# A state-space scan in chunks of five positions, rebuilt in chunks of eight

## The chip, the cores and the metric

The kernel runs on one core of a Trainium2 chip. The metric is the device time of one execution in microseconds (us). The core's engines are PE (TensorE, matrix products into PSUM), DVE (VectorE), ACT (ScalarE), POOL (GpSimd) and SP (SyncE, which here only issues DMAs). They run side by side and wait for each other through semaphores.

## The reference, cut to what matters

Input `x` is (64, 750, 64). Three state-space layers run one after the other; after the first two the sequence is halved by averaging pairs of positions (750, 375, 187). Then come a GRU and a mixture of experts, which the change hardly touches.

```python
def _ssm_layer(x, A_log, Dp, W_dbc, W_dt, b_dt):
    A = -jnp.exp(A_log)
    dbc = jnp.einsum('ble,ce->blc', x, W_dbc)
    delta, Bm, Cm = jnp.split(dbc, [DT_RANK, DT_RANK + N_STATE], axis=-1)
    delta = jax.nn.softplus(jnp.einsum('blr,er->ble', delta, W_dt) + b_dt)
    dA = jnp.exp(delta[..., None] * A)
    dBx = (delta * x)[..., None] * Bm[:, :, None, :]
    # scan over l:  h = dA * h + dBx
    y = jnp.einsum('blen,bln->ble', hs, Cm)
    return y + Dp * x
```

A is broadcast over 64 channels e and 64 states n, so every position of every sequence needs 4096 exponentials, products and sums.

## The kernel before, in words

`ssm` holds the three layers, `tail` the rest. The 64 sequences are 32 pairs; a partition is one state n of one half of the sequences (2 x 64 = 128), and the free axes are position t, pair and channel e. A chunk is T=5 positions: 150, 75 and 38 chunks, 263 in all. Each engine runs the same `period(p)` for chunk p, unrolled over three chunks in a loop, and works ahead for later chunks in it. The order inside a period is written out by hand.

- ACT (L334 to L393): for each channel e an exponential of 128x160 (L382), from `psD` in PSUM into the state buffer `hb` of the next chunk; `hb` has three copies. Between them it makes softplus for two chunks ahead (L351 to L361), copies B and C out of PSUM, splits step sizes into three bf16 parts (L374, L377) and evacuates y (L393).
- PE: `delta_broadcast` (L466 to L473) spreads the step sizes over the 64 states as a matmul of the six bf16 rows in `row` with `sel`; `dx_broadcast` (L405 to L413) does the same with dx into `psX`. `y_group` (L475 to L487) multiplies the states by C, four column groups of the array at a time.
- DVE (L276 to L321), for each half position: `psX` times B (L288), then the sum into the state (L293). The step sizes and dx (L313, L315) and their bf16 remainders (L318, L321) are made between.
- POOL (L244 to L260): the product of decay and previous state, 128x1024, one for each half position.
- SP (L215 to L230): row copies `row<-d` (L203, six a chunk), stores of y (L212, ten a chunk), loads of x (L168), and from layer 1 on loads of the layer below (L185, L187).

Of the kernel before, what the change touches and what calls it, by code (L numbers as in the profile page):

```python
# [12 lines left out]
T = 5  # L13
COLS = T * PAIRS
SEQ = [750, 375, 187]
# [3 lines left out]
SLOTS = 2 * T  # L19
YROWS = 80  # L20
YT = 2 * COLS // YROWS
STEPS = HALF // 2
SPARE = slice(2 * COLS, 3 * COLS)

Z_STEP, B_STEP, C_STEP, P0_STEP, P1_STEP, TR_STEP = 2, 3, 1, 13, 17, 30
DX_STEPS = (0, 4, 7, 10, 13, 17, 20, 23, 26, 29)
Y_GROUPS = (3, 6, 9, 12, 15, 18, 21, 24)
RING = 3


def layer_of(g):
    return 2 if g >= FIRST[2] else 1 if g >= FIRST[1] else 0


def ssm(nc, io):

    ctx = ExitStack()
    with ctx:
# [6 lines left out]
        def sem(name):  # L45
            return ctx.enter_context(nc.semaphore(name))

        xT, AlogT, Dp, WT, Wr, Wdt, bdt, sel_d, id_d = (io[k] for k in ("xT", "AlogT", "D", "WT", "Wr", "Wdt", "bdt", "sel", "ident"))
        y_dram = [nc.dram_tensor(f"y{i}", [CHUNKS[i] * T, PAIRS, 128], FP32, kind="Internal").ap() for i in range(2)]
        y_dram.append(io["y2"])  # L50
        x_dram = [xT, nc.dram_tensor("x1", [CHUNKS[1], 128, COLS], FP32, kind="Internal").ap(), io["x2"]]


        hb = [sb(f"h{k}", [128, T, PAIRS, HALF]) for k in range(3)]
        row = [sb(f"row{k}", [128, 16, 2, COLS], BF16) for k in range(3)]
        cz = [sb(f"cz{k}", [128, PAIRS, 32]) for k in range(3)]
        xin = [sb(f"xin{k}", [128, COLS]) for k in range(3)]
        bt = [sb(f"bt{k}", [128, COLS]) for k in range(3)]
        zt = sb("zt", [128, COLS])
        rz = sb("rz", [128, COLS])  # L60
        dd = sb("dd", [128, 2, COLS])
        d3 = sb("d3", [128, 3, 2, COLS], BF16)
        ysb = sb("ysb", [128, 8, T * HALF])
        yld = sb("yld", [YROWS, YT, 128])
        xprev = sb("xprev", [128, 2, COLS])
        wbd = sb("wbd", [128, 3, 3, 128])
# [3 lines left out]
        wdt = sb("wdt", [128, 3])  # L70
        bd = sb("bd", [128, 3])
        sel = sb("sel", [128, 128], BF16)
        ident = sb("ident", [128, 128])

        psX = ps("psX", [128, 2, 32, PAIRS])
        psD = [ps(f"psD{k}", [128, 512]) for k in range(RING)]
        psC = ps("psC", [128, 512])

        S = {n: sem(n) for n in (
            "s_const s_wz s_wd s_wrep s_ea s_at s_xt0 s_xt1 s_xt2 s_yl s_xp s_tr s_xo s_xs s_xin s_x1s s_rb s_za s_rz s_zl s_bt s_dl s_dd s_p0 "
            "s_r1 s_bb s_p1 s_p2 s_row0 s_row1 s_row2 s_cp s_cz s_db s_exp s_dxb s_m s_u s_h s_c s_ev s_y0 s_y1 s_psz").split()}
        s_row = [S["s_row0"], S["s_row1"], S["s_row2"]]  # L90
        s_xt = [S["s_xt0"], S["s_xt1"], S["s_xt2"]]
        s_y = [S["s_y0"], S["s_y1"]]
        block = ctx.enter_context(nc.Block())
        N_CONST = 10

        turn = [0]

        def plan():

            out = [("one", p) for p in (-3, -2, -1, 0, 1)]  # L100
            for l in range(3):
                a, b = FIRST[l] + 2, FIRST[l] + CHUNKS[l] - 4
                if l == 2:
                    b -= 1
                n = (b - a + 1) // 3
                out.append(("loop", a, n))
                nxt = FIRST[l + 1] + 2 if l < 2 else TOTAL + 2
                out += [("one", p) for p in range(a + 3 * n, nxt)]
            return out

        def run(eng, period):


            def layers(p):
                return [layer_of(g) if 0 <= g < TOTAL else None for g in range(p - 1, p + 4)]
# [123 lines left out]
        def _(pool):  # L239
# [4 lines left out]
            def period(p, k, ls, p0):  # L244
                l = ls[1]
                if l is None:
                    return
# [876 lines left out]
```

## Time and profile before

| | us |
|---|---|
| median of 3 runs (8819.26 to 8822.33) | 8820.09 |
| the profiled execution | 8822.68 |
| its span, first to last instruction | 8820.9 |
| DVE busy | 7978.6 (90%) |
| PE busy | 7529.7 (85%) |
| ACT busy | 7433.9 (84%) |
| POOL busy | 6288.8 (71%) |

Busy time is the time in which at least one instruction of an engine ran. The times of matrix products are modelled at their ends, since products overlap. Idle time of an engine that does not set the end costs nothing.

### The profile page before, as it was taken

What the parts mean: (1) busy time and instruction counts of PE and PEld (TensorE: products, weight loads), DVE (VectorE), ACT (ScalarE), POOL (GpSimd) and SP (SyncE); (2) the same over time, 40 slices, a digit from 0 to 9 for tenths busy, and PEclk for the clock granted to TensorE, in tenths of its full rate; (3) what the DMA queues carried; (4) which work ended last, traced back from release to release, by engine and by line L of the source; (5) the groups of instructions that cost most, each with busy time, mean ns of one, the idle gap of its engine ahead of it and who ended that gap; (6) DMA issues with size and microseconds to landing.
All of it is one profiled execution on the core that took longest, in us unless ns stands there. A gap on an engine that the chain in (4) does not pass through costs nothing. (4 is left out here: it accounts for less than half of the span.)

```text
span 8820.9 us, 153763 instructions
## 1 busy us (share of the span) xinstructions
PE 7529.7 (85%) x35582; PEld 2412.9 (27%) x35582; DVE 7978.6 (90%) x7889; ACT 7433.9 (84%) x22265; POOL 6288.8 (71%) x2673
## 2 busy tenths in 40 slices
PE   7888888888888888888888888888888888859979
PEld 2222222222222222222222222222222222216645
DVE  7999999999999999999999999999999999963358
ACT  8999999999999999999988888888888888833322
POOL 6888888888888888888777777777777777730000
PEclk9999999999999999999999999999999999995569
DMA  0000000000000000000000000000000000010000
GB/s 17 14 15 15 14 15 15 14 15 15 14 15 15 14 15 15 14 15 15 21 24 25 24 26 24 24 25 26 24 24 26 25 24 24 24 35 0 0 0 15
DMA packets 341609, 159.55 MB, mean 18 GB/s; under 512 B 123746, under 2 KB 340997, under 8 KB 341126
## 3 DMA queue, kind: packets, MB, share of 16 engines
q1 hardware_dynamic: 341126, 155.26, 6.8%
q14 instruction: 442, 3.62, 0.1%
q8 instruction: 41, 0.67, 0.0%
HBM read 56.53 MB, written 33.95 MB: 10 GB/s over the span
## 5 line engine op out<-in xcount | busy, mean ns | idle before, releaser
L260 POOL TENSOR_TENSOR h<-h 128x1024 f32<-128x1024 f32 x2624 | 6246.5, 2385 | 1494.3 <-DVE h L293 1322.2
L382 ACT ACTIVATE h<-psD,at 128x160 f32<-128x160 f32 x16832 | 6210.5, 549 | 227.9 <-PE psD L472 141.7
L288 DVE TENSOR_TENSOR psX<-psX,bt 128x1024 f32<-128x1024 f32 x2630 | 3222.9, 1225 | 188.7 <-PE psX L411 177.4
L293 DVE TENSOR_TENSOR h<-h,psX 128x1024 f32<-128x1024 f32 x2630 | 3210.3, 1221 | 90.9 <-POOL h L257 0.4
L472 PE MATMUL psD<-row,sel 6*128 6x320 bf16 x8416 | 3018.3, 455 | 77.8 <-ACT h L382 45.2
L485 PE MATMUL psC<-h,cz 128*32 128x320 f32 x16832 | 2725.5, 741 | 8.1 <-DVE h L293 4.2
L411 PE MATMUL psX<-row,sel 6*128 6x512 bf16 x5260 | 1595.0, 603 | 865.2 <-DVE h L293 846.5
L472 PEld LDWEIGHTS psD<-row,sel 6*128 6x128 bf16 x8416 | 866.0, 107 | 2094.6 <-ACT h L382 1761.6
L393 ACT ACTIVATE ysb<-psC 128x320 f32<-128x320 f32 x2104 | 1098.6, 522 | 43.6 <-PE psC L485 29.1
L411 PEld LDWEIGHTS psX<-row,sel 6*128 6x128 bf16 x5260 | 270.9, 99 | 2523.0 <-DVE h L293 1604.3
L485 PEld LDWEIGHTS psC<-h,cz 128*32 128x32 f32 x16832 | 423.8, 140 | 830.0 <-ACT ysb L393 470.8
L315 DVE TENSOR_TENSOR dd<-dd,xin 128x160 f32<-128x160 f32 x263 | 613.5, 2333 | 9.0
L686 POOL TENSOR_TENSOR hT<-hx,hT 128x352 f32 (+1 forms) x17 | 15.7, 924 | 653.3 <-ACT hx L905 653.3
L446 PE MATMUL psD<-xin,wbd 128*128 128x160 f32 x526 | 237.1, 554 | 164.3 <-ACT xin L341 149.3
L756 DVE SCALAR_TENSOR_TENSOR nt<-rt,bank 64x64 f32<-64x64 f32 x187 | 39.8, 213 | 333.3 <-PE bank L1009 333.3
L341 ACT ACTIVATE xin<-xin 128x160 f32<-128x160 f32 x113 | 38.0, 336 | 291.1 <-DVE xin L305 291.1
L305 DVE TENSOR_TENSOR xin<-xprev 128x160 f32<-128x160 f32 x113 | 270.8, 2396 | 13.4
L891 ACT ACTIVATE rt<-bank 64x64 f32<-64x64 f32 x187 | 40.6, 217 | 261.5 <-PE bank L1008 261.5
L453 PE MATMUL psD<-xin,wbd 128*128 128x160 f32 x526 | 237.1, 555 | 0.5 <-ACT h L382 0.5
L448 PE MATMUL psD<-xin,wbd 128*128 128x160 f32 x526 | 236.9, 554 | 0.0
L693 POOL TENSOR_TENSOR hcp<-hT,xnT 128x512 f32 (+1 forms) x12 | 15.2, 1270 | 274.8 <-PE bank L1045 261.7
L923 ACT ACTIVATE he<-bank,eb 128x512 f32<-128x512 f32 x96 | 65.8, 687 | 164.1 <-PE bank L1030 164.1
(116 smaller groups left out, 4094.7 us busy)
## 6 DMA issues: line engine op xcount, KB each, us to landing
row<-d SPq DMA_DIRECT2D x1578, 40.0 KB
y<-ysb SPq DMA_DIRECT2D x2630, 8.0 KB
yld<-y SPq DMA_DIRECT2D x112, 160.0 KB, 2.4
xin<-xT_in SPq DMA_DIRECT2D x150, 80.0 KB, 1.8
xprev<-xT_in SPq DMA_DIRECT2D x75, 160.0 KB, 2.5
x<-xin SPq DMA_DIRECT2D x113, 80.0 KB, 2.2
xprev<-x SPq DMA_DIRECT2D x37, 160.0 KB, 2.6
out<-ob SPq DMA_DIRECT2D x12, 256.0 KB, 2.3
```

What stands on the lines that cost most here:

```text
L260: nc.gpsimd.tensor_tensor(now, now, before, ALU.mult).then_inc(S["s_u"], 1)
L288: nc.vector.tensor_tensor(psX[:, s % 2], psX[:, s % 2], b_t, ALU.mult).then_inc(S["s_m"], 1)
L293: nc.vector.tensor_tensor(now, now, psX[:, s % 2].rearrange("p e n -> p n e"), ALU.add).then_inc(S["s_h"], 1)
L305: nc.vector.tensor_tensor(xin[k][:].rearrange("p (t n) -> p t n", t=T), pairs[:, 0:2 * T:2, :], pairs[:, 1:2 * T:2, :], ALU.add).then_inc( ...
L315: nc.vector.tensor_tensor(dd[:, 1, :], dd[:, 0, :], xin[kx][:], ALU.mult).then_inc(S["s_dd"], 1)
L382: nc.scalar.activation(hb[ke][:, :, :, e], psD[ring(ke, i)][:, (e % 2) * COLS:(e % 2 + 1) * COLS].rearrange("p (t n) -> p t n", t=T), ACT. ...
L393: nc.scalar.activation(ysb[:, g, :], psC[:, 0:T * HALF], ACT.Copy).then_inc(S["s_ev"], 1)
L411: last = nc.tensor.matmul(psX[:, s % 2, 16 * q:16 * q + 16, :], sel[r, :], row[k][r, :, 1, t * PAIRS:(t + 1) * PAIRS], start=True, stop=True)
L446: nc.tensor.matmul(psD[ring(ke, i)][:, SPARE], wbd[:, l2, 0, :], xin[kx][:], start=True, stop=True).then_inc(S["s_rb"], 1)
L453: nc.tensor.matmul(psD[ring(ke, i)][:, SPARE], wbd[:, ls[1], 2, :], xin[k][:], start=True, stop=True).then_inc(S["s_cp"], 1)
L472: nc.tensor.matmul(psD[ring(k, ep)][:, 0:2 * COLS], sel[r, :], row[k][r, 2 * (ep % 8):2 * (ep % 8) + 2, 0, :], start=True, stop=True).then ...
L485: last = nc.tensor.matmul(psC[32 * j:32 * j + 32, 0:T * HALF], cz[k][:, 4 * g + j, :], hb[k][:, :, 4 * g + j, :], start=True, stop=True)
```

## The change

T goes from 5 to 8, which makes 94, 47 and 24 chunks (165). The state buffer has two copies. The step sizes are stored to DRAM (`store_delta`) and read back, each row by 64 partitions at once, into the state buffer (`fill`); the exponential runs in place there. dx goes to DRAM too and comes back as rows for a matrix product (`load_dxd`): dx times B is made by PE as four products over 32 rows each (`b_matmul`), in fp32, straight into `psX` and `psY`, so that DVE's product with B goes. Of each position, 16 pairs' decay product is made by DVE (`mult_y`) and twice 8 pairs' by POOL, which first waits for DVE's. y is accumulated over four positions in `psO`. x is averaged between layers by matrix products (`X`). The diff's new code, cut to its core; the `period` functions stand in the order SP, then the loops of POOL, DVE, ACT (over e) and PE:

```diff
-T = 5
+T = 8
+T4 = 4
...
+            def fill(c, c0, t):
+                at_c, there = snap(sp, c), snap(sp, c * 16 + 16)
+                if c0 >= 2:
+                    y_done = snap(sp, c * T + (t + 1 - 2 * T))
+                if t == 0:
+                    sp.wait_ge(S["s_dlw"], there)
+                    sp.wait_ge(S["s_dxw"], there)
+                    sp.nop(nofuse=True)
+                if c0 >= 2:
+                    sp.wait_ge(S["s_yt"], y_done)
+                for b in range(2):
+                    sp.dma_start(hb[c0 % 2][64 * b:64 * b + 64, t, :, :].rearrange("k p e -> k (p e)"),
+                                 d_dram[bass.ds(at_c, 1), t // T4, b, t % T4, :].broadcast_to([64, STATE])).then_inc(s_bc[c0 % 2], 16)
...
+                for r in range(8):
+                    src = dx_dram[bass.ds(at_c, 1), T4 * s:T4 * s + T4, 4 * r:4 * r + 4, :].rearrange("c t q (b e) -> (c q b) t e", b=2)
+                    sp.dma_start(dxd[s][r:128:16, :, r, :], src).then_inc(s_dxd[s], 16)
...
+            def period(p, p0):
+                for t in range(T):
+                    if t == 0:
+                        if l[1] is not None:
+                            fill(p + 1, p0 + 1, T - 1)
+                        if l[0] is not None:
+                            load_dxd(p, p0, 1)
+                        if l[-1] is not None:
+                            store_y(p - 1, p0 - 1, 1)
+                        if l[4]:
+                            load_y(p + 4, p0 + 4, l[4])
+                    elif l[2] is not None:
+                        fill(p + 2, p0 + 2, t - 1)
+                    if t == 2 and l[2] is not None:
+                        load_xz(p + 2, p0 + 2, l[2])
+                    if t == 4 and l[1] is not None:
+                        load_dxd(p + 1, p0 + 1, 0)
+                    if t == 5 and l[3] is not None:
+                        store_delta(p + 3, p0 + 3)
+                    if t == 5 and l[0] is not None:
+                        store_y(p, p0, 0)
+                    if t == 7:
+                        if l[4] == 0:
+                            load_xa(p + 4, p0 + 4)
+                        if l[4]:
+                            store_x(p + 4, p0 + 4, l[4])
...
+                for t in range(T):
+                    if t == 0:
+                        pool.wait_ge(S["s_exp"], p + 1)
+                    for x in range(2):
+                        now = hb[k][:, t, x:PAIRS:4, :]
+                        before = hb[k][:, t - 1, x:PAIRS:4, :] if t else hb[1 - k][:, T - 1, x:PAIRS:4, :]
+                        if x == 0:
+                            pool.wait_ge(S["s_my"], p * T + (t + 1))
...
+                            wait(pool, s_hx[x], p * T + (t), p0 * T + (t))
+                            nc.gpsimd.tensor_tensor(now, now, before, ALU.mult).then_inc(s_mx[x], 1)
...
+                for t in range(T):
+                    if here:
+                        mult_y(p, p0, k, t)
+                    if t == 0 and layer_of(p0 - 1) is not None:
+                        add_x(p - 1, p0 - 1, 1 - k, T - 1, 1)
+                    if here:
+                        if t:
+                            add_x(p, p0, k, t - 1, 1)
+                        add_y(p, p0, k, t)
+                        add_x(p, p0, k, t, 0)
+                    if t == 4 and layer_of(p0 + 3) is not None:
+                        delta(p + 3, p0 + 3)
...
+                if l[-1] is not None:
+                    evac_y(p - 1, p0 - 1, 1)
+                if l[0] is not None:
+                    evac_b(p, p0, 1)
+                for e in range(HALF):
+                    if l[1] is not None:
+                        if e == 0:
+                            kx = (p0 + 1) % 2
+                            act.wait_ge(s_bc[kx], turn(p + 1, p0 + 1, 256))
+                        a = hb[(p0 + 1) % 2][:, :, :, e]
+                        ins = nc.scalar.activation(a, a, ACT.Exp, scale=at[:, l[1], e:e + 1])
+                        if e == HALF - 1:
+                            ins.then_inc(S["s_exp"], 1)
...
+            def b_matmul(out, t, q):
+                r = slice(32 * q, 32 * q + 32)
+                return nc.tensor.matmul(out, bst[t // T4][r, t % T4, :], dxd[t // T4][r, t % T4, :, :].rearrange("k r e -> k (r e)"), start=True, stop=True)
...
+            def y(p, p0, k, t):
...
+                for g in range(8):
+                    for j in range(4):
+                        i = 8 * j + g
+                        at_c = (t4 * PAIRS + i) * 8
+                        if i == PAIRS - 1 and (t < T - 1 or layer_of(p0 + 1) is not None):
+                            pe.wait_ge(s_mx[1], p * T + (t + 2))
+                        last = nc.tensor.matmul(psO[32 * j:32 * j + 32, g * HALF:(g + 1) * HALF], cz[s][:, at_c:at_c + 32], hb[k][:, t, i, :],
+                                                start=(t4 == 0 and g == 0), stop=(t4 == 3 and g == 7))
+                last.then_inc(S["s_yt"], 1)
...
+                for t in range(T):
+                    if t == 0 and l[-1] is not None:
+                        y(p - 1, p0 - 1, 1 - k, T - 1)
+                    if t and l[0] is not None:
+                        y(p, p0, k, t - 1)
+                    if l[1] is not None:
+                        B(p + 1, p0 + 1, l[1], t)
+                    if t == 1 and l[0] is not None:
+                        C(p, p0, l[0], 1)
+                    if t == 2 and l[3] is not None:
+                        Z(p + 3, p0 + 3, l[3])
+                    if t == 5 and l[1] is not None:
+                        C(p + 1, p0 + 1, l[1], 0)
+                    if t == 6 and l[4]:
+                        X(p + 4, p0 + 4, l[4])
+                    if l[0] is not None:
+                        b_x(p, p0, t, 1)
+                    if t < T - 1 and l[0] is not None:
+                        b_y(p, p0, t + 1)
+                        b_x(p, p0, t + 1, 0)
```

In `tail`, y comes in by four DMAs a group instead of one or two, and its transposition is a product with a permutation matrix.

## Rows read from the trace of the kernel before

**Rows 1.** The page, part 1: busy time and instructions of each engine.
```profile
PE 7529.7 (85%) x35582; PEld 2412.9 (27%) x35582; DVE 7978.6 (90%) x7889; ACT 7433.9 (84%) x22265; POOL 6288.8 (71%) x2673
```
**Rows 2.** Stretches: us busy (x) of PE, PEld, DVE, ACT, POOL; clock, DMA, GB/s.
```profile
30.00:3000.00 2970.00, 2565.08 (x12483) 714.04 (x12482) 2789.87 (x2464) 2792.97 (x8361) 2436.66 (x1026) 1.00 0.06 15
...
7820.00:8821.00 1001.00, 830.77 (x3044) 525.38 (x3044) 516.05 (x1344) 305.32 (x847) 32.78 (x35) 0.67 0.04 10
...
8599.70:8603.10 3.40, 3.40 (x11) 1.77 (x10) 1.52 (x3) 0.69 (x1) 0.00 (x0) 0.50 0.00 0
8603.10:8606.50 3.40, 3.40 (x16) 1.66 (x15) 2.72 (x5) 0.69 (x1) 0.00 (x0) 0.99 0.00 0
```
**Rows 3.** Groups by line: engine, operation, shapes, count, busy us, mean ns, idle before.
```profile
L260 POOL TENSOR_TENSOR h<-h 128x1024 f32<-128x1024 f32 x2624 | 6246.5, 2385 | 1494.3 <-DVE h L293 1322.2 <-ACT h L382 124.3
L382 ACT ACTIVATE h<-psD,at 128x160 f32<-128x160 f32 x16832 | 6210.5, 549 | 227.9 <-PE psD L472 141.7
L288 DVE TENSOR_TENSOR psX<-psX,bt 128x1024 f32<-128x1024 f32 x2630 | 3222.9, 1225 | 188.7 <-PE psX L411 177.4
L293 DVE TENSOR_TENSOR h<-h,psX 128x1024 f32<-128x1024 f32 x2630 | 3210.3, 1221 | 90.9 <-POOL h L257 0.4
...
L341 ACT ACTIVATE xin<-xin 128x160 f32<-128x160 f32 x113 | 38.0, 336 | 291.1 <-DVE xin L305 291.1
...
L693 POOL TENSOR_TENSOR hcp<-hT,xnT 128x512 f32 (+1 forms) x12 | 15.2, 1270 | 274.8 <-PE bank L1045 261.7 <-DVE xnT L732 13.1
L846 ACT ACTIVATE sq<-xnT 128x512 f32 (+1 forms) x24 | 15.1, 629 | 83.3 <-DVE xnT L724 83.3
```
**Rows 4.** Timeline of DVE and POOL from 4003 us: start, us, instruction.
```profile
4003.79 2.35 DVE L315 TENSOR_TENSOR dd<-dd,xin 128x160 f32<-128x160 f32 x1
...
4003.60 2.35 POOL L260 TENSOR_TENSOR h<-h 128x1024 f32<-128x1024 f32 x1 [0.18 <-DVE h L293]
```
**Rows 5.** Timeline of ACT from 4001 us.
```profile
4001.18 2.15 ACT L382 ACTIVATE h<-psD,at 128x160 f32<-128x160 f32 x6
4002.98 0.62 ACT L393 ACTIVATE ysb<-psC 128x320 f32<-128x320 f32 x1
```
**Rows 6.** Timeline of PE in the scan, at 4001 and 7726 us.
```profile
4001.56 1.29 PE L485 MATMUL psC<-h,cz 128*32 128x320 f32 x8
4002.79 0.61 PE L411 MATMUL psX<-row,sel 6*128 6x512 bf16 x2
...
7726.69 0.90 PE L448 MATMUL psD<-xin,wbd 128*128 128x160 f32 x2
```
**Rows 7.** Timeline of PE in the tail, from 8599 us.
```profile
8600.89 0.60 PE L1043 MATMUL bank<-eb2r,one 3*128 3x512 bf16 x1
8601.42 1.97 PE L1045 MATMUL bank<-ew,he 128*128 128x128 f32 x8
...
8604.19 0.38 PE L1043 MATMUL bank<-eb2r,one 3*128 3x512 bf16 x1
```
**Rows 8.** Timeline of SP's DMA issues, at 4011 and 7830 us.
```profile
4011.77 3.52 SPq L203 DMA_DIRECT2D row<-d  x6
4015.60 8.34 SPq L212 DMA_DIRECT2D y<-ysb  x10
4024.28 0.34 SPq L168 DMA_DIRECT2D xin<-xT_in  x1
...
7829.97 7.62 SPq L622 DMA_DIRECT2D ew<-ew_in  x1
```
**Rows 9.** Table by stretches at the tail's large load: last two columns DMA share, GB/s.
```profile
7830.00:7835.00 5.00, 0.00 (x0) 0.00 (x0) 0.00 (x0) 0.00 (x0) 0.00 (x0) 1.00 0.90 259
7835.00:7840.00 5.00, 0.00 (x0) 0.00 (x0) 0.00 (x0) 0.00 (x0) 0.00 (x0) 1.00 1.14 361
```
**Rows 10.** DMA issues: KB each, median us from issue to landing.
```profile
xin<-xT_in SPq DMA_DIRECT2D x150, 80.0 KB, 1.8
...
out<-ob SPq DMA_DIRECT2D x12, 256.0 KB, 2.3
```

More of the change, by code:

```diff
@@ L67, in ssm @@
+        ysb = [sb(f"ysb{s}", [128, 512]) for s in range(2)]
+        ynat = sb("ynat", [128, 4, 128])
+        xprev = sb("xprev", [128, 2, COLS])
+        wz = sb("wz", [128, 3, 128])
+        wbc = sb("wbc", [128, 3, 2, 128])
+        brow = sb("brow", [1, 3, 128])
+        one = sb("one", [1, 128])
+        wdtb = sb("wdtb", [128, 3, HALF])
         wr = sb("wr", [128, 3])
@@ L123, in run @@
                     with eng.Fori(0, n) as i:
[L124 to L126 removed]
+                        for j in range(2):
+                            period(i * 2 + (a + j), a + j)
         def wait(eng, s, value, least):
@@ new lines, in B @@
+            def B(c, c0, l, t):
+                s, t4, k = t // T4, t % T4, c0 % 2
+                if t == 0:
+                    pe.wait_ge(s_xz[k], turn(c, c0, 48))
+                if t4 == 0:
+                    wait(pe, S["s_Be"], c * 2 + (s), c0 * 2 + (s))
+                for q in range(4):
+                    last = nc.tensor.matmul(psB[32 * q:32 * q + 32, t4 * 128:(t4 + 1) * 128], xz[k][:, t, :, q:PAIRS:4].rearrange("k v r -> k (v r)"), wbc[:, l, 0, :], start=True, stop=True)
+                if t4 == 3:
+                    last.then_inc(S["s_B"], 1)
@@ new lines, in X @@
+            def X(c, c0, l):
+                n = c - FIRST[1]
+                pe.wait_ge(S["s_yl"], (n + 1) * 64)
+                pe.wait_ge(S["s_xp"], (n + 1) * 16)
+                if layer_of(c0 - LEAD + 1) is not None:
+                    pe.wait_ge(S["s_cz"], (c - LEAD + 1) * 4 + 2)
+                pairs = xprev[:].rearrange("k v (t n) -> k (v t) n", n=PAIRS)
+                for v in range(2):
+                    nc.tensor.matmul(psW[:, 0:COLS], dg[:, l - 1, :], pairs[:, v:2 * T:2, :], start=(v == 0), stop=False)
+                for u in range(4):
+                    last = nc.tensor.matmul(psW[:, u * 64:(u + 1) * 64], ynat[:, u, :], pm[:], start=False, stop=(u == 3))
+                last.then_inc(S["s_xn"], 1)
@@ new lines, in period @@
+            def period(p, p0):
+                l = {d: layer_of(p0 + d) for d in range(-1, LEAD + 1)}
+                k = p0 % 2
+                for t in range(T):
[18 more added lines that the diff above has]
+                        b_x(p, p0, t + 1, 0)
+                    if t == T - 1 and l[1] is not None:
+                        b_y(p + 1, p0 + 1, 0)
+                        b_x(p + 1, p0 + 1, 0, 0)
```

633 lines of the change are left out of this document (290 added, 343 removed).

## The prediction

> **What bounds the kernel now.** I read first the page's busy shares: no engine is idle, DVE leads with 90%, PE and ACT follow with 85% and 84% [rows 1]. That is an average, so the table by stretches comes next. The scan over the three layers ends near 7820 us, the rest (GRU and experts) takes 1001 us and is hardly touched by the change [rows 2]. In layer 0 DVE is busy 2790 of 2970 us and ACT 2793 [rows 2]. So the scan is bound by DVE, with ACT level with it. Its 263 chunks of five positions (150, 75 and 38) share some 7780 us, 29.6 us each. In one DVE does ten products of 1.225 us and ten sums of 1.221 us, 24.5 us [rows 3], and the four small steps on dd. One of these takes 2.35 us for 160 columns, because POOL started a product 0.19 us before it, and it ended only when POOL's had [rows 4]: two operands in SBUF cannot be read by DVE while POOL reads its own.
>
> **PE's clock, which the table of stretches does not show.** It prints 1.00 for the scan [rows 2]. But a bf16 matmul of 512 columns takes 0.60 us there [rows 6], as one of the same width does in the tail where 0.50 was granted, and not 0.38 us as it does where 0.99 was [rows 2, 7]. I take the scan to run at the lower level (1.2 GHz). Before the tail's clock rises, matmuls of 128 rows stand there one behind another [rows 7].
>
> **What the change takes away.** Per position DVE did four passes of 1.22 us (4.9 us). After it does one product and one sum of 1024 columns and two sums of 512 (half of 1.22 and a fixed part: 0.69 us each), 3.8 us [rows 3]; PE's broadcasts of the step sizes go, and the exponentials are 64 x 165 = 10560 instructions of 256 columns instead of 16832 of 160 [rows 3]. The chunks of eight positions are 94, 47 and 24; the sum below is made per chunk.
>
> **The scan of one chunk.** POOL waits for DVE's product (s_my), and DVE's next product waits for POOL's reading to end. So a position costs one product, 1.22 us, then two POOL products of 512 columns, 1.27 us each [rows 3], and two signals, say 0.1 us: 3.86 us, within which DVE's other 2.6 us lie. Eight make 30.9 us. PE must finish its outer products in the same time. Two matmuls in different row groups start together: L411's pair takes 0.61 us, where two in turn would need 0.43 us more for the second's 512 columns at 1.2 GHz [rows 6]; four column groups run together as well, since eight records of y take 1.29 us, two rounds of 0.53 us and a drain (an fp32 matmul shows as two records, each of two cycles a column) [rows 6]. So I count the four outer products as one: two rounds of 1024 cycles, 1.71 us at the lower level and 0.85 at the upper. y (eight groups of four, 64 columns where the row had 320) is 1.71 or 0.86 us, B 0.43 or 0.21. From the end of POOL's second product the chain runs over the last matmul of y, B, the outer product and the sum of 512 columns to the next such product: at the upper level about 0.3+0.3+1.0+0.7+1.3 = 3.6 us, below 3.86. With C, Z and the layers' X between, 35 us a chunk. Each step has some 4 us of matmuls with all rows in use and few waits between, denser than anything in the scan before, so I take the upper level for most of it.
>
> **ACT and the fill, one behind the other.** This is what I expect to end last. Chunk c+2's last row of step sizes may only be written when y of chunk c, position 7, is done; its last matmul waits for POOL's second product of chunk c+1's first position. From the moment chunk c+1's exponentials are done: DVE's product 1.22, POOL's two 2.54, the last y 0.4, signals 0.2; then SP issues two transfers, 0.83 us each with their address arithmetic, as y's rows go (ten in 8.34 us) [rows 8]; a MB lands. 80 KB land in 1.8 us, 256 KB in 2.3 [rows 10], and a long load from DRAM ran at 361 GB/s [rows 9], so 1.05 MB costs about 2.9 + 1.6 = 4.5 us. In all 10.6 us in which ACT has nothing but the two evacuations at its turn's start. Then 64 exponentials. Now six follow each other in 1.80 us, start to start 0.30 us for 160 columns [rows 5]. For 256 the bounds are 0.30 (nothing grows) and 0.48 (all grows); two SBUF rows of 160 and 512 columns, 336 and 629 ns, give 0.83 ns a column, so 0.38 [rows 3]; the source is now SBUF and read in strides, which no row shows, so I take 0.41, 26.2 us. The other ACT work in that stretch (two evacuations of 512 columns, four of C, four of the softplus) is 4.4 us, an estimate: ten by some 0.44 us each, between a row of 320 columns (0.62, of which it holds ACT half a us) and one of 160 (0.34) [rows 3, 5]. A chunk then costs 10.6 + 26.2 + 4.4 = 41.2 us, six more than the scan.
> The Trainium skill (VectorE: DVE Perf Modes, section on the TRN2 errata) says that ScalarE pays a fixed 224 cycles for an SBUF source against 172 for PSUM. By it an exponential in place would cost (224+256)/1.2 = 400 ns, an estimate, the chunk 40.6 us and the forecast 8040 us; this case's 0.30 us for 160 columns from PSUM is a little above the page's 0.28.
>
> **SP's queue, level with it.** Each DMA holds SP: 0.34 us for 128 partitions, 0.6 for 64 or fewer, and 0.2 more where addresses are computed [rows 8]. Now a chunk costs SP 12.3 us. After: sixteen fills (0.82 each, 13.1), sixteen gathers of dx rows (0.85, 13.6), eight stores of y (6.6), the step sizes' stores (1.4), four loads of x (2.7), and waits and address steps (3.0): 40.4 us. In layers 1 and 2 five loads of the layer below and a store of x replace one load: 44.8 us. Nothing hides that: fills and stores stand in one queue, and what is late there is the next chunk's last fill. So layer 0 goes by ACT's chain, 41.2 us, and the others by SP, 44.8 us. DMA itself has room: 8.4 MB a chunk are 23 us at 361 GB/s and 32 at 259 [rows 9].
>
> **Sum.** Constants, first fill and first exponentials about 80 us (an estimate: eight fills at 4.5 us, the 26 us of exponentials and some 18 us of loads and softplus ahead of them). 94 x 41.2 = 3873; 70 x 44.8 = 3136; the last chunk's scan and stores 45; the tail 1001. Span 8135, and the profiled run's own 8822.68 lies 1.8 us over its span and 2.6 over the median of 8820.09, so about 8137 us, 7.8% less. The change breaks even at (8821 - 80 - 45 - 1001)/164 = 46.9 us a chunk.
>
> **Rivals.**
> *PE stays at the lower level* (slower). Speaks for it: the whole scan ran there, 7.8 ms long [rows 2, 6, 7], and at every chunk's end PE has some six idle us. Then a position is y 1.71 (up to 2.5 if weight loads of 32 columns are not hidden), B 0.43, outer product 1.71 and its drain 0.2, DVE's sum 0.7, signals 0.3: 5.0 to 5.9 us. With C, Z and X (a whole fp32 matmul pair takes 0.90 us [rows 6]) the scan is 45 to 52 us in layer 0 and 49 to 55 in the others, over ACT's 41.2; at 48.5 and 51.5 the time is 9290 us. It decides from 46.9 us. Against it: the dense stretch in each step, as in the tail before the rise. Chance 0.16.
> *SP's transfers cost more than their rows* (slower or near). 46 DMAs a chunk (51 in layers 1 and 2); at 1.0 us each with 2 us of waits that is 48 and 53 us, and 9350 us; at 0.93 it is 8800. For it: a load issued behind 3 MB held SP for 7.62 us [rows 8], so a full queue stalls the issuer, and fills are 1 MB. Against: the fills use 60% of the rate seen. Chance 0.13.
> *Cheaper instructions* (faster still). If an exponential stays at 0.30 us and a DMA costs SP 0.65, ACT's chain is 34 us and SP's 33 and 37; the scan and X on PE set 35.5 and 38 us: 7125 us. Halfway lies 7600. Chance 0.20.
> *The fill is slow* (slower). 64 partitions read the same 8 KB at the same time, which no row shows. It decides below 8.4 MB / 46.9 us = 179 GB/s, half of [rows 9]; at 130 GB/s a chunk is 65 us and the time 11800 us. Chance 0.04. The Trainium skill (DMA: Bandwidth & Descriptors, Latency and other measured facts) reports copies falling from 207 to 103 GB/s where the partitions' streams lie at the same HBM channel; by that a MB takes 10 us. No row here shows it.
> *It doesn't do what it says*: fp32 outer products of four row groups run in turn, since the rows show bf16 pairs only. 6.8 us a position at the lower level, 3.4 at the upper: 75 or 43 us a chunk. Chance 0.04.
>
> **How the numbers follow.** My case, 0.43, covers 7850 to 8400 us: exponentials of 0.38 to 0.46 us, a chunk of 39.5 to 45.5. The range of 7350 to 9150 takes in half of the faster case and the lower halves of PE's and SP's. A measurement of this kernel tells 0.2% from no change. Slower by more holds 0.16, 0.04, most of the last and half of SP's case: 0.28; within 0.2% 0.02; faster 0.70.
>
> **What would show it.** DVE's product of two SBUF operands never overlapping POOL's; start to start 0.41 us between exponentials; ACT idle some 5 us or more at each chunk's start, ended by the fill; SP's DMA pitch 0.83 us with little waiting; a 0.38 against 0.60 us reading of equal matmuls for PE's level; some 200 GB/s in the scan's stretches where 15 stood. I am wrong if the scan's positions take over 5 us, if SP is never idle, or if a fill lands in over 8 us.

## The result: 31% slower, and the profile after

The changed kernel takes 11538.1 us (median of four, 11533.77 to 11541.08) where the kernel before takes 8819.67: a ratio of 1.308, with a 95% interval of 1.306 to 1.310. The forecast was 8137 us and its range ended at 9150.

The page's busy shares of the changed kernel, to be laid beside [rows 1]:

```profile
PE 6446.6 (56%) x111854; PEld 3806.0 (33%) x111854; DVE 5376.9 (47%) x6963; ACT 8944.6 (78%) x13460; POOL 3402.9 (30%) x2686
```

DVE and POOL lost what the prediction took from them: DVE went from 90% to 47%. ACT grew, from 7434 to 8945 us, though it makes 10560 exponentials where it made 16832 (PE's weight loads grew too, but overlap its products). The groups by line say which of its instructions (the columns are those of [rows 3]):

```profile
L438 ACT ACTIVATE h<-h,at 128x256 f32<-128x256 f32 x10560 | 7910.9, 839 | 1066.7 <-DMA h<-dl 1058.4
L307 POOL TENSOR_TENSOR h<-h 128x512 f32<-128x512 f32 x2634 | 3358.8, 1281 | 7025.5 <-DVE h L337 3704.0
L343 DVE TENSOR_TENSOR h<-h,psX 128x512 f32<-128x512 f32 x2640 | 1803.3, 683 | 3910.2 <-PE psX L466 3909.9
L337 DVE TENSOR_TENSOR h<-h 128x1024 f32<-128x1024 f32 x1317 | 1639.6, 1245 | 1150.8 <-ACT h L438 1150.8
```

DVE's product (1.245 us), its half sum (0.683) and POOL's product (1.281) cost what was predicted. An exponential lasts 839 ns. ACT's timeline over one chunk (start, us, instruction, count, and in brackets the idle time before it and what ended it):

```profile
4010.34 14.10 ACT L438 ACTIVATE h<-h,at 128x256 f32<-128x256 f32 x19
4028.88 0.60 ACT L390 ACTIVATE ysb<-psO 128x512 f32<-128x512 f32 x1 [4.44 <-PE psO L499]
4029.37 0.59 ACT L396 ACTIVATE bst<-psB 128x512 f32<-128x512 f32 x1
4035.84 3.78 ACT L438 ACTIVATE h<-h,at 128x256 f32<-128x256 f32 x5 [5.88 <-DMA h<-dl]
...
4099.22 3.00 ACT L438 ACTIVATE h<-h,at 128x256 f32<-128x256 f32 x4 [6.38 <-DMA h<-dl]
```

Nineteen exponentials take 14.10 us, so one starts (14.10 - 0.84)/18 = 0.74 us after the other; over all chunks the median is 0.73. The chunk is 4099.22 - 4035.84 = 63.4 us, and its shape is the predicted one: exponentials, a stretch between two turns of ACT (a turn is the run of one chunk's 64 exponentials) in which ACT waits for the last y and for the fill (4024.4 to 4035.8, 11.4 us; 12.0 in the mean), and 4.5 us of other work.

So the difference is in the main one term. From the end of one turn to the end of the next, layer 0's chunk is 63.1 us instead of 41.2, the others' 63.4 instead of 44.8: 94 x 21.9 + 70 x 18.6 = 3361 us. The first turn ends at 115 us where the forecast had 80, 35 us more. Behind the last turn stand 1046 us, as forecast (45 + 1001). Together that is 3396 us of the 3401 between forecast and measurement. The exponentials alone, 64 x (0.73 - 0.41) = 20.5 us a chunk, are nearly all of layer 0's part; in the other layers, whose forecast held 3.6 us for SP's queue that did not come, they are more than the difference.

### The profile page after: what moved, and what is told of

It is laid out like the page before. It is cut to its first block and busy times, and to the rows that moved or that the text cites. A ratio compares the mean times of both kernels' runs of the same rounds, so it can differ in the third digit from the quotient of the medians.

```text
span 11532.0 us, 291751 instructions
## 1 busy us (share of the span) xinstructions
PE 6446.6 (56%) x111854; PEld 3806.0 (33%) x111854; DVE 5376.9 (47%) x6963; ACT 8944.6 (78%) x13460; POOL 3402.9 (30%) x2686
## 3 DMA queue, kind: packets, MB, share of 16 engines
q8 instruction: 1052, 17.24, 0.7%
## 5 line engine op out<-in xcount | busy, mean ns | idle before, releaser
L438 ACT ACTIVATE h<-h,at 128x256 f32<-128x256 f32 x10560 | 7910.9, 839 | 1066.7 <-DMA h<-dl 1058.4
L307 POOL TENSOR_TENSOR h<-h 128x512 f32<-128x512 f32 x2634 | 3358.8, 1281 | 7025.5 <-DVE h L337 3704.0
L499 PE MATMUL psO<-h,cz 128*32 128x64 f32 x84480 | 2276.4, 268 | 2706.5 <-DVE h L343 2187.8
L343 DVE TENSOR_TENSOR h<-h,psX 128x512 f32<-128x512 f32 x2640 | 1803.3, 683 | 3910.2 <-PE psX L466 3909.9
L499 PEld LDWEIGHTS psO<-h,cz 128*32 128x32 f32 x84480 | 1902.6, 141 | 4344.8 <-issue 4080.5
L337 DVE TENSOR_TENSOR h<-h 128x1024 f32<-128x1024 f32 x1317 | 1639.6, 1245 | 1150.8 <-ACT h L438 1150.8
L466 PE MATMUL psX<-dxd,bst 32*128 32x512 f32 x5280 | 2101.4, 870 | 0.0
L466 PE MATMUL psY<-dxd,bst 32*128 32x512 f32 x5280 | 2072.4, 871 | 0.0
L510 PE MATMUL psB<-wbc,xz 128*32 128x128 f32 x10560 | 810.4, 373 | 2128.9 <-ACT bst L396 2120.3
L349 DVE TENSOR_TENSOR h<-h,psY 128x1024 f32<-128x1024 f32 x1320 | 1601.8, 1214 | 0.1
```

Source lines behind the costliest of these rows:

```text
L307: nc.gpsimd.tensor_tensor(now, now, before, ALU.mult).then_inc(s_mx[x], 1)
L337: nc.vector.tensor_tensor(now, now, before, ALU.mult).then_inc(S["s_my"], 1)
L343: nc.vector.tensor_tensor(now, now, psX[x][:].rearrange("k (r e) -> k r e", e=HALF), ALU.add).then_inc(s_hx[x], 1)
L349: nc.vector.tensor_tensor(now, now, psY[:].rearrange("k q (r e) -> k r q e", e=HALF), ALU.add).then_inc(S["s_hy"], 1)
L438: ins = nc.scalar.activation(a, a, ACT.Exp, scale=at[:, l[1], e:e + 1])
L466: return nc.tensor.matmul(out, bst[t // T4][r, t % T4, :], dxd[t // T4][r, t % T4, :, :].rearrange("k r e -> k (r e)"), start=True, stop=True)
```

## The experiments

A time with a ratio beside it, and that of e12_whole, is the median of four runs; the others are of one run.

**One instruction at a time.** 

> A kernel of its own that holds only single instructions (the scan and the tail are left out; the output is zeros): twelve exponentials in a row of each form, with every other engine and the DMA queues still, then two of the forms again while broadcast fills run, then a few forms of DVE and PE. In the changed kernel an exponential follows the one before after 0.73 us for 256 columns, where 0.41 was predicted. Theory S (an SBUF source read with a step of 256 bytes is the cost): in place at that step 0.72 us; 256 adjacent columns in place 0.40; adjacent source to strided target 0.40; strided source to adjacent target 0.72; PSUM source to strided target 0.38. Rival I (reading and writing the same place): adjacent columns in place 0.72 as well, and strided source to another tile 0.40. Rival B (steps that are a multiple of 64 columns): steps of 63 and 65 columns 0.40. Rival L (load from DMA and the other engines): 0.40 at the kernel's step while all is quiet, 0.72 beside the fills. By the Trainium skill (SBUF - State Buffer, section on the two sides, the note on 16-byte cachelines), which holds that at least two reads must fall in one 16-byte line, a step of two columns costs nothing and a step of four or more pays. No row here shows it yet.

ACT's timeline, twelve exponentials a row. In order: in place with a step of 64 columns (the kernel's form); adjacent in place; adjacent source to strided target; strided source to adjacent target; PSUM to strided target; in place with steps of 2, 3, 4, 8, 16, 32, 63 and 65 columns; 160 columns with a step of 64; 512 adjacent; pairs of adjacent columns; runs of 32; and beside the fills the first two once more.

```profile
50.61 8.70 ACT L145 ACTIVATE h<-h,at 128x256 f32<-128x256 f32 x12 [48.60 <-DMA out<-z]
59.35 4.89 ACT L149 ACTIVATE h<-h,at 128x256 f32<-128x256 f32 x12
64.27 6.15 ACT L153 ACTIVATE h<-w,at 128x256 f32<-128x256 f32 x12
70.45 7.47 ACT L157 ACTIVATE w<-h,at 128x256 f32<-128x256 f32 x12
77.95 5.77 ACT L161 ACTIVATE h<-pa,at 128x256 f32<-128x256 f32 x12
83.76 5.01 ACT L165 ACTIVATE h<-h,at 128x256 f32<-128x256 f32 x12
88.80 6.35 ACT L169 ACTIVATE h<-h,at 128x256 f32<-128x256 f32 x12
95.18 7.68 ACT L173 ACTIVATE h<-h,at 128x256 f32<-128x256 f32 x12
...
126.73 8.01 ACT L189 ACTIVATE h<-h,at 128x256 f32<-128x256 f32 x12
134.78 7.98 ACT L193 ACTIVATE h<-h,at 128x256 f32<-128x256 f32 x12
142.79 6.15 ACT L197 ACTIVATE h<-h,at 128x160 f32<-128x160 f32 x12
148.97 7.45 ACT L201 ACTIVATE h<-h,at 128x512 f32<-128x512 f32 x12
156.45 5.31 ACT L205 ACTIVATE h<-h,at 128x256 f32<-128x256 f32 x12
161.80 4.89 ACT L209 ACTIVATE h<-h,at 128x256 f32<-128x256 f32 x12
173.68 8.70 ACT L214 ACTIVATE h<-h,at 128x256 f32<-128x256 f32 x12 [7.00 <-DMA g<-dl]
182.42 4.89 ACT L218 ACTIVATE h<-h,at 128x256 f32<-128x256 f32 x12
```

A row less the last one's length, over eleven, is the distance of two starts. The kernel's form costs 0.72 us with every other engine and the DMA queues still, and 0.72 beside the fills: rival L falls. Adjacent in place is 0.40: rival I falls. Steps of 63 and 65 columns are 0.66: rival B falls. A strided source adds 0.22 us (0.62), a strided target 0.10 (0.50), both together 0.32. So theory S holds for the larger part, and the target has a share that it did not give it. A step of two columns costs nothing (0.41), of three 0.52, of four 0.63. Runs of 32 are as good as adjacent (0.40). Strided, 96 more columns cost 0.21 us, 2.2 ns a column; adjacent it is 0.21 us for 256, 0.83 ns.

The Trainium skill (SBUF — State Buffer, the note on 16-byte cachelines in the section "SBUF: two separate sides") says that two accesses must fall in one 16-byte line to hide the memory's latency. By that rule a step of two columns is free and a step of four pays, and the trace agrees: 0.41 against 0.63 us. The note's figure of four fp32 columns for a free stride, read as a step of four, does not fit the 0.63, and the rule does not give the rise from 0.63 to 0.72 at longer steps.

**The same exponentials on adjacent columns.** 

> The changed kernel with the same 64 exponentials of 256 columns a chunk, each on 256 adjacent columns instead of one channel's (so with one channel's scale on all channels of these columns). Theory S: an exponential takes 0.40 us from start to start, ACT's chain falls from 63.3 to 12.0 + 25.6 + 4.5 = 42 us a chunk, and the time to 11538 - 165 x 64 x 0.33 = about 8050 us, near the prediction. Rival I or L (cost stays with the instruction whatever its pattern): 0.73 us and 11500 us. Rival PE (the next bound is PE, still half the time at the lower level: 48 us a chunk): the exponentials are cheap, but the time stops near 9200 us.

```diff
-                        a = hb[(p0 + 1) % 2][:, :, :, e]
+                        a = hb[(p0 + 1) % 2][:].rearrange("k t p e -> k (t p e)")[:, 256 * e:256 * e + 256]
```

9631 us, 1.090 times the kernel before (1.088 to 1.093). ACT's timeline:

```profile
4001.90 7.69 ACT L438 ACTIVATE h<-h,at 128x256 f32<-128x256 f32 x19
...
4024.01 2.10 ACT L438 ACTIVATE h<-h,at 128x256 f32<-128x256 f32 x5 [8.45 <-DMA h<-dl]
```

Nineteen exponentials take 7.69 us where they took 14.10: they are down to 0.40 us each, so rivals I and L fall in the whole kernel too. That gave back 1907 us; but theory S expected 8050 us, and rival PE's 9200 was passed as well. ACT's turn fell to 33 us in layer 0, and the stretch between two turns grew from 12.0 to 18.4. Something else now sets 51.6 us a chunk there.

**Almost no exponentials.** 

> The changed kernel with its exponentials made by eight instructions of 2048 adjacent columns a chunk instead of 64 of 256 (one channel's scale on all channels). ACT then needs some 15 us for them and its chain 12 + 15 + 4.5 = 32 us a chunk, so the bound below it shows. If the prediction's scan is right (PE at the upper level, 35 us a chunk; SP 34 us by the rows of the changed kernel): about 165 x 35 + 1170 = 6950 us. If PE stays at the lower level: 48 us a chunk and 9100 us. If SP is the bound at the predicted 40 to 45 us: 7900 us.

9523 us, 50.8 us a chunk in layer 0: ACT is out of it. Neither of the two lower forecasts came, and the highest, PE at the lower level (9100), was passed by 4.6%. PE's timeline shows a chunk's start (x counts records, two for an fp32 matmul):

```profile
3999.64 1.10 PE L467 MATMUL psX<-dxd,bst 32*128 32x512 f32 x2
...
4005.53 1.07 PE L500 MATMUL psO<-h,cz 128*32 128x64 f32 x30 [4.77 <-issue]
4009.95 1.23 PE L500 MATMUL psO<-h,cz 128*32 128x64 f32 x34 [3.35 <-issue]
...
4012.97 2.04 PE L467 MATMUL psX<-dxd,bst 32*128 32x512 f32 x2
```

In the middle of one y PE stands 4.77 and 3.35 us for nothing that the profile names ("issue"). The DMA records of 4000.5 to 4010 us hold three instruction fetches of 16 KB, which begin at 4000.8, 4001.3 and 4007.4 and last 2.0, 2.1 and 1.1 us: each pause outlasts the fetches in it. After such a pause the outer products take 2.04 us instead of 1.10, and the table by stretches (engines' busy us, then the granted clock) has 0.50 there:

```profile
4010.00:4020.00 10.00, 6.74 (x123) 3.90 (x122) 3.55 (x4) 2.60 (x3) 2.55 (x2) 0.50 0.51 112
...
4040.00:4050.00 10.00, 5.92 (x166) 3.38 (x162) 8.13 (x10) 6.20 (x5) 5.93 (x5) 1.00 0.71 160
```

In layer 0 the shortest time of each of the eight positions sums to 34.5 us, against the 35 forecast for the scan. That is a sum of best cases: the shortest whole chunk there took 43.4 us.

**Fewer instructions on PE.** 

> The kernel with adjacent exponentials (e2_contig) and y made by a quarter of the matmuls: one of 256 columns over four neighbouring pairs in place of four of 64, with C laid out so that the rows for each pair stand apart; the columns that PE streams are the same, its records per chunk fall from 678 to about 290. Theory F (instruction fetch): in e2_contig and e3_eight PE stands still 6 to 7 us a chunk in gaps in which a 16 KB instruction fetch ends (6.5 such fetches a chunk; the kernel before has almost none), and behind each gap its clock is at the lower level. With fewer instructions the fetches fall to about 2.8 a chunk, the gaps below 3 us, and the chunk from 51.6 to 42 to 45 us, where ACT's chain sets it: 8100 to 8600 us. Rival C (the clock alone: PE's stream has too many waits to keep the upper level, whatever is fetched): the chunk stays at 49 us or more, 9300 us or more.

```diff
-                for g in range(8):
+                for g in range(2):
                     for j in range(4):
-                        i = 8 * j + g
+                        i = 8 * j + 4 * g
...
-                        last = nc.tensor.matmul(psO[32 * j:32 * j + 32, g * HALF:(g + 1) * HALF], cz[s][:, at_c:at_c + 32], hb[k][:, t, i, :],
+                        last = nc.tensor.matmul(psO[32 * j:32 * j + 32, g * 256:(g + 1) * 256], cz[s][:, at_c:at_c + 32], hb[k][:, t, i:i + 4, :].rearrange("k p e -> k (p e)"),
```

9074 us (1.029; 1.027 to 1.031), between the two forecasts. Beside what is shown, C's copy and the stores of y follow the new order. The page's lines for instruction fetches (queue, packets, MB, share), first of e2_contig, then of this kernel:

```profile
q8 instruction: 1052, 17.24, 0.9%
```
```profile
q8 instruction: 67, 1.10, 0.1%
```

The kernel before has 41 packets there. From 1000 to 4000 us, inside layer 0, e2_contig has 378 fetches (6.5 a chunk), and PE's waits that end with "issue" sum to 391 us (6.7 a chunk); the largest group of them (total, times, longest):

```profile
PE psO L499 <- issue: 312.8, 129, 6.4
```

In the same stretch of this kernel there is neither a fetch nor such a wait. The mean granted clock rose from 0.71 to 0.83, and layer 0's chunk fell from 51.6 to 47.1 us. Theory F holds for 4.5 us a chunk, not for the 6.6 to 9.6 that it gave. Over all 165 chunks the 557 us saved are 3.4 us each. A fetch's own record lasts 1.07 us in the mean in the kernel before, which has no fills, and 1.32 in e2_contig; why PE stands longer than that was not tried.

**Only that, in the changed kernel.** 

> The changed kernel with only y's merged matmuls, the exponentials as they were (one channel, a step of 256 bytes). If the strided exponentials alone set the changed kernel's chunk (12.0 + 46.7 + 4.6 = 63.3 us), fewer PE instructions shorten only the stretch between two turns of ACT, which y's end is part of, by 1 to 3 us: 11050 to 11400 us. If PE's fetches are a second cause beside the exponentials, that stretch falls below 8 us and the time below 10900 us.

11498 us: 40 us less than the changed kernel, where 140 to 490 were expected. Under the strided exponentials PE's pauses cost next to nothing.

**ACT's order.** 

> e4_merged with three of ACT's small steps at other places among its exponentials: the copy of B for the next chunk's first half after exponential 14 instead of 34, the copy of y after 26 instead of 38, the copy of C after 50 instead of 44. In e4_merged fetches are rare (0.6 a chunk) and the chunk is still 46 to 48 us: PE stands 5.9 us in the middle of the chunk before its product for B, which waits for that copy, which stands behind 34 exponentials that began late because ACT waited 8.2 us for the fill; then PE's clock is low for two positions. Theory O (ACT's order): without that wait the chunk falls to ACT's own chain of 12 + 25.6 + 4.5 = 42 us, the time to 8100 to 8350 us. Rival C (PE's clock, whatever is waited for): 46 us or more, 8950 us or more.

```diff
-                    if e == 34 and l[1] is not None:
+                    if e == 14 and l[1] is not None:
                         evac_b(p + 1, p0 + 1, 0)
-                    if e == 38 and l[0] is not None:
+                    if e == 26 and l[0] is not None:
                         evac_y(p, p0, 0)
```

9064 us, as before it, which is rival C's range and not theory O's. The wait moved: ACT now stands 4.0 us at the copy of B until PE has read the old one.

```profile
4034.30 0.60 ACT L397 ACTIVATE bst<-psB 128x512 f32<-128x512 f32 x1 [3.99 <-PE psY L467]
```

**A layout in which each channel keeps its own scale.** 

> A version with each channel's own scale: the state is kept as (position, channel, pair), so that an exponential reads and writes runs of 32 adjacent columns; step sizes are turned by two products with the identity and two copies a chunk, and go to DRAM in that order with 128-byte pieces (one DMA more a chunk); merged y and the order of ACT as in e6_early. By theory S of e1_probe its exponentials cost 0.40 us as adjacent ones do, and the chunk is that of e6_early plus at most 1 us: 8150 to 8500 us, below the kernel before (8820 us). If POOL or DVE pays for runs of 32 and 64 bytes (not seen for DVE in e1_probe, not tried for POOL) or PE for its moving columns in pieces of 16 bytes: 9000 us or more.

```diff
-        hb = [sb(f"h{k}", [128, T, PAIRS, HALF]) for k in range(2)]
+        hb = [sb(f"h{k}", [128, T, HALF, PAIRS]) for k in range(2)]
...
-                        a = hb[(p0 + 1) % 2][:].rearrange("k t p e -> k (t p e)")[:, 256 * e:256 * e + 256]
+                        a = hb[(p0 + 1) % 2][:, :, e, :]
```

9159 us (1.038): the layout costs 1% beside e6_early. DVE and POOL pay nothing for it (POOL's 512 columns 1.26 us, 1.28 in e6_early), nor does PE for pieces of four columns (fourteen records of y 1.06 us in both). The expected 8500 did not come; ACT's order is that of e6_early, with its wait at the copy.

**The order between the two.** 

> e7_layout with ACT's small steps between the two earlier orders: the copy of B after exponential 24, of y after 34, of C after 48. In e6_early and e7_layout the copy after 14 came too soon: ACT stood 4.0 us there until PE had read B's first half (fourth position), and PE 3.3 us for y's copy. Theory O, corrected (the copy must fall neither before the fourth position is read nor after the fifth needs it): no wait of over 2 us there, the chunk is ACT's chain of 42 us and the first positions at PE's lower level hidden in it: 44 us or less in layer 0, 8300 to 8600 us. Rival C (the first three positions of each chunk run at PE's lower level, 6.2 us each instead of 4.4, behind the pause of PE while the fill lands and the exponentials end, and set the chunk whatever ACT's order): 46 us or more, 8950 us or more.

The copies stand after exponentials 24, 34 and 48. 8977 us (1.018; 1.016 to 1.020), 45.9 us a chunk in layer 0 and 51 in the others. Theory O's 44 us did not come; by the number this is rival C's case (46 us or more, 8950 us or more), which the next run was made to test. But ACT's wait for the fill has grown:

```profile
4002.32 0.59 ACT L417 ACTIVATE bst<-psB 128x512 f32<-128x512 f32 x1
4013.04 1.31 ACT L459 ACTIVATE h<-h,at 128x256 f32<-128x256 f32 x3 [10.13 <-DMA h<-dl]
```

**PE kept busy.** 

> e8_order with eight matmuls of 256 columns more at the start of each chunk on PE, whose results nobody reads; they stand in the stretch in which PE waits for the last exponentials. Rival C: PE then keeps the upper level into the first positions (granted clock near 1.0 there instead of 0.5), these take 4.4 us instead of 6.2, and the chunk is 4 to 6 us shorter than in e8_order, 8100 to 8400 us. Theory O: the chunk is ACT's chain, so the same as e8_order within 1 us. If the added matmuls only stand in the way of y's last group, it is 1 to 3 us longer.

```diff
+            def warm(c, c0):
+                pe.wait_ge(S["s_cz"], c * 4 + 2)
...
+                for i in range(8):
+                    nc.tensor.matmul(psW[:, 256:512], ident[:], wbc[:].rearrange("k l v n -> k (l v n)")[:, 0:256], start=True, stop=True)
```

9048 us (1.026), 70 us more: 0.4 us a chunk, 0.6 in layer 0, less than the third forecast's 1 to 3. The added products take 3.72 us in front of y's last group. They could not raise PE's level there, because it was already up. A chunk's first ten us in e8_order (granted clock, DMA share and GB/s last), and the added products here:

```profile
4042.30:4047.30 5.00, 3.45 (x34) 1.28 (x31) 4.44 (x5) 0.43 (x1) 2.48 (x2) 1.00 1.02 227
4047.30:4052.30 5.00, 3.21 (x40) 1.50 (x40) 3.08 (x5) 0.66 (x2) 2.51 (x2) 1.00 1.06 207
```
```profile
4051.11 3.72 PE L561 MATMUL psW<-wbc,ident 128*128 128x256 f32 x16
```

Over layer 0 the granted clock of e8_order is 0.93 or more in each of the three stretches of 5 us behind ACT's last exponential. So the trace of e8_order itself speaks against rival C, and PE's level at the start of a chunk is not what remains.

**Half the bytes of the fill.** 

> e8_order with half of every fill: the step sizes go to 32 of each 64 states only (4.2 MB a chunk instead of 8.4); the other states keep what they hold and get a scale of 0, so a decay of 1. Instructions and waits are the same. Theory D (DMA is the next bound): in e1_probe the fills, alone on the chip, ran at 219 GB/s, so 8.4 MB are 38 us of a chunk of 46, and the last fill lands 9 to 10 us after its issue because others stand before it; with half the bytes it lands in some 5 us, and the chunk falls to 42 us in layer 0 (8300 us or less). Rival P (the order of the positions on PE, DVE and ACT sets the chunk): 45 us or more, 8850 us or more.

```diff
-                    sp.dma_start(hb[c0 % 2][64 * b:64 * b + 64, t, :, :].rearrange("k p e -> k (p e)"),
-                                 d_dram[bass.ds(at_c, 1), b, t, :].broadcast_to([64, STATE])).then_inc(s_bc[c0 % 2], 16)
+                    sp.dma_start(hb[c0 % 2][64 * b:64 * b + 32, t, :, :].rearrange("k p e -> k (p e)"),
+                                 d_dram[bass.ds(at_c, 1), b, t, :].broadcast_to([32, STATE])).then_inc(s_bc[c0 % 2], 16)
```

7859 us, 41 us a chunk in all layers. Theory D holds: with the same instructions, bytes made the difference. The fill's line among the DMA issues (KB each, median us to landing), in e8_order and here:

```profile
h<-dl SPq DMA_DIRECT2D x2640, 512.0 KB, 9.8
```
```profile
h<-dl SPq DMA_DIRECT2D x2640, 256.0 KB, 3.9
```

**The same halving in the changed kernel.** 

> The changed kernel with the same half fills. If only the last fill's landing (6.8 us at the median) reaches the path, and the exponentials do not depend on the traffic, the stretch between ACT's turns falls from 12.0 by 2.4 us and the turn of 51 us stays: 11538 - 165 x 2.4 = about 11140 us. If the traffic is what makes the exponentials slow: they fall below 0.73 us, and the time falls below 10500 us.

11076 us: the stretch between ACT's turns falls by 3.1 us, from 12.0 to 8.9, and the exponentials stay at 843 ns each. The fill was a second, smaller term of the changed kernel, some 460 us by this.

**One transfer for both halves.** 

> e8_order with each position's fill as one transfer to all 128 partitions instead of two of 64 one behind the other; the bytes are the same, the issues half. In e1_probe, with the chip otherwise still, the fills ran at 219 GB/s, in e8_order at no more, while the load of 128 partitions in the tail of the kernel before ran at 361. Theory W (64 partitions are only half of the way into SBUF; the Trainium skill, SBUF - State Buffer, section on the DMA port swizzle, gives 8 of 16 ports to partitions 0 to 63): the fills go at 340 GB/s or more, a MB lands 2 us sooner, and the chunk falls as with half the bytes in e10_half (7859 us): 7850 to 8200 us, which beats the kernel before. Rival H (64 readers of one DRAM row are the limit): 219 GB/s as before, and only SP's saved issues show: 8800 us or more.

```diff
-                for b in range(2):
-                    sp.dma_start(hb[c0 % 2][64 * b:64 * b + 64, t, :, :].rearrange("k p e -> k (p e)"),
-                                 d_dram[bass.ds(at_c, 1), b, t, :].broadcast_to([64, STATE])).then_inc(s_bc[c0 % 2], 16)
+                src = d_dram[bass.ds(at_c, 1), :, t, :].rearrange("c b f -> (c b) f").unsqueeze(1).broadcast_to([2, 64, STATE])
+                sp.dma_start(hb[c0 % 2][:, t, :, :].rearrange("k e p -> k (e p)"), src).then_inc(s_bc[c0 % 2], 16)
```

28166 us. The page has the DMA queue at 14.7% of 16 engines over the whole span and 56 GB/s, about two engines' worth, for a transfer whose source has an outer count of two. It says nothing of W or H, except that a packet of 8 KB takes 0.31 us there and 0.59 in e8_order (means over 168960 packets of the trace): a packet is not slow by itself.

**The halves on alternate partitions.** 

> e8_order with the two halves of the sequences on alternate partitions (state n of half b on partition 2n+b instead of 64b+n), so that each fill of 64 partitions is spread over all 128; transfers, bytes and issues are those of e8_order, and C is copied with a scale of 0 or 1 per partition. In e12_whole the single transfer went by two of the 16 DMA engines alone (56 GB/s over the span), but each 8 KB packet took 0.31 us instead of 0.59: an engine by itself is not slow. Theory W (64 neighbouring partitions are half of the way into SBUF): with all partitions in reach a packet takes 0.3 to 0.4 us beside 15 others, the fills go at 330 GB/s or more, and the time falls to 7850 to 8200 us (e10_half, half the bytes: 7859). Rival H (64 readers of one DRAM row): packets stay near 0.59 us and the time within 1% of e8_order's 8977 us.

```diff
-                const(at[h, :, :], io["AlogT"].rearrange("l n e -> n l e"))
+                const(at[b:128:2, :, :], io["AlogT"].rearrange("l n e -> n l e"))
...
-                    sp.dma_start(hb[c0 % 2][64 * b:64 * b + 64, t, :, :].rearrange("k p e -> k (p e)"),
+                    sp.dma_start(hb[c0 % 2][b:128:2, t, :, :].rearrange("k p e -> k (p e)"),
```

8027 us, 0.9095 times the kernel before (0.908 to 0.911). Theory W holds; rival H falls, since the readers of one row are as many as before. A packet of 8 KB is down to 0.37 us. The queue's share of the engines' time, in e8_order and here, for the same 1584 MB, and the fill's landing:

```profile
q1 hardware_dynamic: 928428, 1583.60, 81.9%
```
```profile
q1 hardware_dynamic: 928188, 1583.80, 59.2%
h<-dl SPq DMA_DIRECT2D x2640, 512.0 KB, 5.4
```

The fills alone had shown the limit in e1_probe, with the DMA share at its full (last columns: DMA share and GB/s):

```profile
175.00:205.00 30.00, 0.00 (x0) 0.00 (x0) 17.18 (x15) 12.28 (x23) 0.00 (x0) 1.00 1.02 221
```

The Trainium skill (SBUF — State Buffer, "Door 1: The DMA port swizzle") gives partitions 0 to 63 eight of 16 ports of 27.2 GB/s each, an estimate of 218 GB/s for such a transfer. The 219 to 221 GB/s of the probe agree, and so does the gain on alternate partitions.

**And that alone.** 

> The changed kernel with the same alternate partitions and nothing else. Theory W: the last fill lands some 2 us sooner, as with half the bytes in e11_half_alone (11076 us), and the exponentials stay: 11050 to 11250 us. Rival H: 11500 us or more.

11087 us, as with half the bytes. The exponentials (841 ns) hold the rest.

## Why the prediction was wrong

The step that failed stands in the part on ACT and the fill: "For 256 the bounds are 0.30 (nothing grows) and 0.48 (all grows)", and then "read in strides, which no row shows, so I take 0.41". The unknown was named and then priced at 0.03 us above a row of adjacent columns. The measured 0.73 lies outside both bounds, because they let only the number of columns grow. [rows 3, 5] hold no strided read from SBUF: the exponentials before read PSUM and only wrote with a step of 64 columns. With nothing near, the upper end belonged at a multiple, and from 0.50 us on (46.9 - 15 us of the rest, over 64) the change loses: this was the rival on the slower side, and it was missing. The 400 ns that the prediction takes from the Trainium skill (VectorE: DVE Perf Modes, section on the TRN2 errata) agree with adjacent columns in e1_probe (0.40 us), and the stride comes on top. (Its 8040 us takes 0.6 us off all 164 chunks, though by its own account layers 1 and 2 go by SP; layer 0 alone gives some 8080.) The rule on 16-byte lines that stands in the Trainium skill (SBUF — State Buffer, cited above) spoke against the change, and the prediction did not use it.

The other steps:
- **The fill** was priced at 361 GB/s [rows 9], from a load of 128 partitions; transfers to 64 neighbouring ones run at 219. The stretch between turns was 12.0 us instead of 10.6, and alternate partitions gave back 2 us of it (e14_inter_alone). The rival on a slow fill asked from what rate on the transfers alone set the chunk (below 179 GB/s), and 219 is above that; but the last fill's landing stands on ACT's chain at any rate.
- **SP's queue** was priced too high. A pair of fills takes 1.13 to 1.23 us, not 1.64, and four stores of y 1.70, not 3.3. It bound nothing in the changed kernel; layers 1 and 2 cost what layer 0 does.
- **PE's level.** Taking "the upper level for most of it" was wrong. In the changed kernel PE is at both levels within a chunk: at the upper one while positions follow each other, at the lower one after it has stood still (last three columns: granted clock, DMA share, GB/s):

```profile
4010.00:4015.00 5.00, 3.26 (x121) 2.16 (x125) 4.82 (x6) 4.97 (x8) 2.81 (x3) 1.00 1.04 241
...
4020.00:4025.00 5.00, 0.00 (x0) 0.00 (x0) 0.44 (x1) 4.43 (x7) 0.00 (x0) 0.50 0.89 184
```

  The mean over the scan is 0.67 to 0.70. It was no cause here, since ACT's chain accounts for the chunk; in e3_eight, where it mattered, the pauses came first and the low level behind them, and without the pauses (e4_merged) the mean rose.
- **The scan** of 35 us is open. Its best positions sum to 34.5 us (e3_eight), but no run had a whole chunk of layer 0 under 37 us. Right was the reading that products of four row groups in fp32 run together: 1.10 us for four at the upper level, where one after the other would be 3.4.
- **What was not foreseen** is PE's instruction fetch. PE's matmul records went from 35582 to 111854, and instruction fetches from 41 to 1052. It hid behind ACT in the changed kernel (40 us by e5_merged_alone) and cost 4.5 us a chunk of layer 0 where ACT was fast.

Right in kind was the chain that ends last in layer 0 (y, fill, exponentials), what it consists of, and that the change could win: with the exponentials on runs, fewer PE instructions, and the halves on alternate partitions, the same idea takes 8027 us.

## What to carry to other kernels

Price an instruction by how its operands lie, not only by their size: where the columns that ACT reads and writes in SBUF lay four or more apart, 256 of them took 0.63 to 0.72 us instead of 0.40, and in pairs 0.43. When a resource's price comes from a row of another shape (128 partitions instead of 64, a load instead of a broadcast), keep the two apart until a probe joins them. And where one term is far above the rest, take it away and look again: here three more limits stood close behind it, and the gain came only with the last.

## What the runs showed of the hardware

- ACT, 256 columns in SBUF in place: 0.40 us adjacent, in runs of 32, or with a step of two; 0.43 in pairs; 0.63 with a step of four; 0.64 to 0.72 with steps of 8 to 65. PSUM to a strided target: 0.46.
- DVE pays nothing for runs of 16 columns or for a PSUM operand with a step of 64: 1.22 us in all four forms of e1_probe, as in [rows 3].
- PE's moving columns do pay: 64 records of y took 1.93 us with adjacent columns and 2.92 with a step of 32 (e1_probe; 1.93 is also what they take at a granted 0.50 in e3_eight). In pieces of four adjacent columns they pay nothing (e7_layout).
- DMA to 64 neighbouring partitions: 219 to 221 GB/s with little else running; the same bytes to 64 alternate ones took a third less of the engines' time (81.9% of 8977 us, then 59.2% of 8027). A transfer whose source has an outer count of two kept about two engines busy, 56 GB/s (e12_whole).
- PE's program of the changed kernel is fetched again in every chunk (17.24 MB in 1052 packets, some 100 KB a chunk); pauses of PE without a releaser stand beside the fetches, 3.4 and 4.8 us in the chunk shown of e3_eight, 6.4 us at the longest in e2_contig.
